# Two value transposes of a window-attention kernel share a PSUM bank, and ScalarE copies out every second pair

## The chip, the cores and the metric

The kernel runs on all 8 cores of one Trainium2 chip. Each core handles 4 of the 32 sequences, and the cores exchange nothing. The metric is the device time of the slowest core, in microseconds (us).

## The reference

Each sequence has 2048 tokens of width 1024. The layer is a "macaron": half a mixture-of-experts stage, windowed attention, and the other half.

```python
x = x + 0.5 * ffn(layernorm(x))          # 8 experts, the best one counts, gate = its probability
x = x + attn(layernorm(x))               # 16 heads of 64, blocks of 128 queries, window of 3 blocks
x = x + 0.5 * ffn(layernorm(x))

# attn, per query block of 128 and head
qkv = x @ w_qkv                          # 1024 -> 3 * 1024
scores = q @ k.T * 64 ** -0.5            # keys of the block before, this one and the next
attn = softmax(where(abs(ki - 128 - qi) <= 128 and in_range, scores, -inf))
out = (attn @ v) @ w_proj + b_proj
```

## The kernel before

A core works through its 4 sequences one after another. A sequence is 16 blocks of 128 tokens, and it passes three phases.

- Phase A, the first expert stage: 8 passes over the 16 blocks, one for each expert, with 16 matmuls of 512 columns for each block (L475).
- Phase B, attention: 8 groups of two blocks. `qkv_group(g)` computes q, k and v of blocks 2g and 2g+1; after it `attn_block(b)` runs for each block whose right neighbour is ready. That is block 0 after group 0, blocks 2g-1 and 2g after group g, and block 15 too after group 7.
- Phase C, the second expert stage, as phase A with 7 passes.

The program is a list of steps in one written order. Each engine replays its own steps in that order; it never takes a later step ahead of one that waits. Between engines, a step waits for semaphore counts: `PEs`, `DVs` and `ACs` count what TensorE, VectorE and ScalarE have finished. A wait that is covered by an earlier wait on the same semaphore is left out (`last_wait`). On VectorE and ScalarE the replay also puts a drain ahead of a step that touches a name used in the last 10 steps, unless a drain has stood since.

What happens in `qkv_group`, around the change:

- For f = 0 to 23, eight matmuls of 256 columns (L651) fill a PSUM bank, `PS` bank f % 2. f = 0 to 7 is q, 8 to 15 is k, 16 to 23 is v, numbered fv = 0 to 7. The weights come by DMA in six loads of 1 MB, four f each, on SyncE's queue.
- For each fv the bank, which holds v transposed for two blocks and two heads, is copied to `vfeat`: by VectorE (L701) for even fv, by ScalarE (L707) for odd fv. TensorE then transposes its two halves of 128 columns into `PT` (L321, in `transpose128`), one into each of the two banks of `PT`, and VectorE copies each out to `vtok` (L324). After that TensorE goes on to the matmuls of the next f.
- The group's result is the set of all its copies (`all_ev`); the scores of the attention block wait for it.

What follows the group's last transposes: for a block b of 1 or more, `ln_stats(b - 1)` is written ahead of `attn_block(b)`. It is the layernorm of the block before, for phase C: two `bn_stats` (L333, L337) and a `bn_aggr` (L340) on VectorE, two small activations on ScalarE (`lnv` L344, `inv` L349), and the normalising step on VectorE (`xn_st`, L354). Then come the block's scores on TensorE (L762), the exponentials on ScalarE (`ekm`, L771 and L777, one for each head), masks on VectorE (L796), and the product with `vtok` on TensorE (L820). Block 0 has no `ln_stats` ahead of it.

The transposes of a layernorm or of the attention output go through another helper, `transpose_burst`: four transposes into one bank of `PT` and one copy, by VectorE for bank 0 and by ScalarE for bank 1. Its bank alternates with the counter `trb_rot`; that of `transpose128` alternates with `tr_rot`.

Of the kernel before, what the change touches and what calls it, by code (L numbers as in the profile page):

```python
# [26 lines left out]
R_V = 6  # L27
# [13 lines left out]
def tk(*parts):  # L41
    best = {}
    for p in parts:
        if p is None:
            continue
        if isinstance(p, tuple):
            p = [p]
        for s, v in p:
            if best.get(s, 0) < v:
                best[s] = v  # L50
    return list(best.items())
# [58 lines left out]
def build_nc(n_seq=SEQ_PER_CORE, n_blk=NBLK, phases=("A", "B", "C"), taps=(), b_stop=3):  # L110
# [20 lines left out]
    sch = Sched()  # L131
    PEs = sch.sem("pe")
    DVs = sch.sem("dv")
# [158 lines left out]
    def transpose_burst(srcs, dst_ap, waits, wkey):  # L292
        n = len(srcs)
        bank_i = trb_rot[0] % 2
        trb_rot[0] += 1
        wl = tk(tbank_rel[bank_i], waits, t_ident)
        pt = None
        for j, s_ap in enumerate(srcs):
            pt = sch.emit("tensor",
                          lambda t, ss=s_ap, bb=bank_i, jj=j: t.transpose(  # L300
                              PTh[:, 1024 * bb + 128 * jj: 1024 * bb + 128 * (jj + 1)],
                              ss, ident[:, :]),
                          wl if j == 0 else None,
                          PEs if j == n - 1 else None, 1)
        src_ap = PTh[:, 1024 * bank_i: 1024 * bank_i + 128 * n]
        if bank_i == 0:
            ev = sch.emit("vector",
                          lambda v, d=dst_ap, s2=src_ap: v.tensor_copy(d, s2),
                          tk(pt), DVs, 1, reads=["pt"], writes=[wkey])
        else:  # L310
            ev = sch.emit("scalar",
                          lambda sc, d=dst_ap, s2=src_ap: sc.copy(d, s2),  # L312
                          tk(pt), ACs, 1, reads=["apt"], writes=["a" + wkey])
        tbank_rel[bank_i] = tk(ev)
        return ev

    def transpose128(src_ap, dst_ap, waits, rkey, wkey):
        b = tr_rot[0] % 2
# [247 lines left out]
    for s in range(n_seq):  # L566
# [56 lines left out]
        if "B" in phases:  # L623
# [5 lines left out]
            def qkv_group(g):  # L629
# [7 lines left out]
                for jb in range(6):  # L637
                    sl = qload_i[0] % 2
                    qload_i[0] += 1
                    fbase = 4 * jb  # L640
                    wt = dma_s(wqkv_sb[:, sl, :, :, :],
                               wqc_d[:, fbase:fbase + 4, :, :],
                               tk(wq_rel[sl], qc_box[0]))
                    for fi in range(4):
                        f = fbase + fi
                        bk = f % 2
                        wl = tk(bank_rel[bk], wt, ln2_t[blks[0]], ln2_t[blks[1]])
                        tm = None
                        for k in range(KC):
                            tm = sch.emit("tensor",  # L650
                                          lambda t, kk=k, bb=bk, ss=sl, ii=fi: t.matmul(  # L651
                                              bank(bb, 0, 256),
                                              wqkv_sb[:, ss, ii, kk, :],
                                              xnT[:, kk, 2 * g:2 * g + 2, :],
                                              start=(kk == 0), stop=(kk == KC - 1)),
                                          wl if k == 0 else None,
                                          PEs if k == KC - 1 else None, 1)
                        wq_rel[sl] = tk(wq_rel[sl], tm)
                        if f < 8:
                            eng, sem = (("vector", DVs) if bk == 0  # L660
                                        else ("scalar", ACs))
                            def _cp(d_, s_, dve=(bk == 0)):
                                def f_(e2, d=d_, ss=s_, dv_=dve):
                                    return (e2.tensor_copy(d, ss) if dv_
                                            else e2.copy(d, ss))
                                return f_
                            ev1 = sch.emit(eng, _cp(qT[:, (2 * g) % R_QT, ff, :]
                                                    if False else
                                                    qT[:, (2 * g) % R_QT, f, :],
                                                    bank(bk, 0, 128)),  # L670
                                           tk(tm, qt_rel[(2 * g) % R_QT]), sem, 1,
                                           reads=[f"ps{bk}"], writes=[f"qT:{2*g}"])
                            ev2 = sch.emit(eng, _cp(qT[:, (2 * g + 1) % R_QT, f, :],
                                                    bank(bk, 128, 128)),
                                           tk(qt_rel[(2 * g + 1) % R_QT]), sem, 1,
                                           reads=[f"ps{bk}"], writes=[f"qT:{2*g+1}"])
                            bank_rel[bk] = tk(ev2)
                            all_ev += [ev1, ev2]
                        elif f < 16:
                            eng, sem = (("vector", DVs) if bk == 0  # L680
                                        else ("scalar", ACs))
                            def _cp2(d_, s_, dve=(bk == 0)):
                                def f_(e2, d=d_, ss=s_, dv_=dve):
                                    return (e2.tensor_copy(d, ss) if dv_
                                            else e2.copy(d, ss))
                                return f_
                            ev1 = sch.emit(eng, _cp2(kT[:, (2 * g) % R_KT, f - 8, :],
                                                     bank(bk, 0, 128)),
                                           tk(tm, kt_rel[(2 * g) % R_KT]), sem, 1,
                                           reads=[f"ps{bk}"], writes=[f"kT:{2*g}"])  # L690
                            ev2 = sch.emit(eng, _cp2(kT[:, (2 * g + 1) % R_KT, f - 8, :],
                                                     bank(bk, 128, 128)),
                                           tk(kt_rel[(2 * g + 1) % R_KT]), sem, 1,
                                           reads=[f"ps{bk}"], writes=[f"kT:{2*g+1}"])
                            bank_rel[bk] = tk(ev2)
                            all_ev += [ev1, ev2]
                        else:
                            fv = f - 16
                            if bk == 0:
                                ev = sch.emit("vector",  # L700
                                              lambda v, bb=bk, ff=fv: v.tensor_copy(  # L701
                                                  vfeat[:, ff % 2, :], bank(bb, 0, 256)),
                                              tk(tm, sm_rel.get(("vfeat", fv % 2))), DVs, 1,
                                              reads=[f"ps{bk}"], writes=[f"vf:{fv%2}"])
                            else:
                                ev = sch.emit("scalar",
                                              lambda sc, bb=bk, ff=fv: sc.copy(  # L707
                                                  vfeat[:, ff % 2, :], bank(bb, 0, 256)),
                                              tk(tm, sm_rel.get(("vfeat", fv % 2))), ACs, 1,
                                              reads=[f"aps{bk}"], writes=[f"avf:{fv%2}"])  # L710
                            bank_rel[bk] = tk(ev)
                            trs = []
                            for half, b2 in enumerate(blks):
                                dtv = transpose128(
                                    vfeat[:, fv % 2, 128 * half:128 * (half + 1)],
                                    vtok[:, b2 % R_V, 2 * fv:2 * fv + 2, 0:64],
                                    tk(ev, v_rel[b2 % R_V], t_vones),
                                    rkey="pt", wkey=f"v:{b2}")
                                trs.append(dtv)
                                all_ev.append(dtv)  # L720
                            sm_rel[("vfeat", fv % 2)] = tk((PEs, PEs.count))
                return tk(*all_ev)

# [370 lines left out]
```

How the kernel before makes its waits and increments, by code:

```python
    def replay_engine(self, eng_name, eng):  # L75
        last_wait = {}
        wpos = {}
        rpos = {}
        idx = 0
        cleared_below = -10**9
        WINDOW = 10
        for en, fn, waits, inc, reads, writes in self.steps:
            if en != eng_name:
                continue
            if eng_name in ("vector", "scalar"):
                idx += 1
                hz = max(
                    [wpos.get(r, -10**9) for r in reads]
                    + [max(wpos.get(w, -10**9), rpos.get(w, -10**9)) for w in writes]
                    + [-10**9])
                if hz >= cleared_below and idx - hz <= WINDOW:
                    eng.drain()
                    self.n_drains += 1
                    cleared_below = idx
                for w in writes:
                    wpos[w] = idx
                for r in reads:
                    rpos[r] = idx
            for sem, val in waits:
                if last_wait.get(sem.name, 0) >= val:
                    continue
                eng.wait_ge(sem.handle, val)
                last_wait[sem.name] = val
            inst = fn(eng)
            if inc is not None:
                sem, nn = inc
                inst.then_inc(sem.handle, nn)
```

## Time and profile before

| | us |
|---|---|
| median of 3 runs | 7817.88 |
| lowest and highest run | 7744.11 and 8095.36 |
| the profiled execution | 7744.11 |
| its span on the slowest core (core 7) | 7742.6 |

The profiled execution is also the lowest of the three runs. Its span, from the first to the last instruction of the slowest core, is 1.5 us shorter than its time. In the views, PE is TensorE's matmuls, PEld its weight loads, DVE is VectorE, ACT is ScalarE, SP is SyncE. A timeline row gives the start in us, the time that it took, engine, line, operation, output<-inputs, shapes and count, and in brackets how long the engine was idle before it and what it had waited for.

### The profile page before, as it was taken

Reading aid. Unit: us, or ns where it says so; the run is one execution under the profiler, and the core shown is the slowest. Engines: PE = TensorE matmul, PEld = TensorE weight load, DVE = VectorE, ACT = ScalarE, POOL = GpSimd, SP = SyncE. Lnnn points to the kernel's source line nnn. Section 1 sums busy time; section 2 is a strip of 40 time slices with the busy share of each in tenths; the row PEclk is TensorE's granted clock in tenths of the full one; section 3 lists DMA queues with packets and bytes.
Section 4 is the critical chain, followed back from the end, with each engine's and each line's share of the span. In section 5 each row is a group of like instructions: output and inputs, shape, how many; then the busy total and the mean of one; then the engine's idle time right before and its main releaser. Section 6 shows DMA issues by size and latency. Waiting matters only on the chain.

```text
span 7742.6 us, 102936 instructions; the slowest of 8 cores (7681.7 to 7742.6 us)
## 1 busy us (share of the span) xinstructions
PE 5978.8 (77%) x33414; PEld 3078.7 (40%) x33414; DVE 2759.4 (36%) x8327; ACT 2178.5 (28%) x4737; POOL 73.7 (1%) x143
## 2 busy tenths in 40 slices
PE   2898666599789765669969976657996996666799
PEld 1344334344334433434424444333442444433344
DVE  2323333432432334343243233344324323333422
ACT  1222222322322222222332222222232222222223
POOL 0000000000000000000000000000000000000000
PEclk9899776699889866779979987677997997776799
DMA  6112111011411211101231121110222122111012
GB/s 131 22 37 73 55 66 66 23 33 34 98 30 36 88 49 50 66 23 33 42 90 33 40 81 66 45 54 23 44 60 61 33 44 77 66 66 44 16 40 66
DMA packets 58355, 407.30 MB, mean 53 GB/s; under 512 B 7016, under 2 KB 7016, under 8 KB 23408
## 3 DMA queue, kind: packets, MB, share of 16 engines
q0 software_dynamic: 19680, 159.43, 11.4%
q1 hardware_dynamic: 38160, 241.29, 8.7%
q8 instruction: 288, 4.72, 0.2%
q14 instruction: 227, 1.86, 0.1%
HBM read 520.26 MB, written 39.85 MB: 72 GB/s over the span
## 4 chain that ended last, share of the span: by engine, by line
PE 66%; DVE 9%; ACT 8%; DMA 8%; issue 7%; DVEq 2%; ACTq 0%; SPq 0%; POOL 0%; POOLq 0%
PE PS L475 45%; PE PS L651 8%; PE PS L910 5%; DMA wqkv_sb<-wqc 4%; PE PS L820 4%; PE PT L300 2%; DMA y<-out_st 2%; ACT ekm L771 2%; DVEq L92 1%; ACT ekm L777 1%; DVE mv L337 1%; DVE anorm L851 1%; ACT xnT L312 1%; PE PT L321 1%; DVE vfeat L701 1%
## 5 line engine op out<-in xcount | busy, mean ns | idle before, releaser
L475 PE MATMUL PS<-wexp,xnT 128*128 128x512 bf16 x16384 | 3739.0, 391 | 109.2 <-DMA wexp<-ew 96.5
L475 PEld LDWEIGHTS PS<-wexp,xnT 128*128 128x128 bf16 x16384 | 1627.4, 100 | 2116.0 <-issue 294.7
L495 ACT ACTIVATE ffn_tmp<-PS,pcoef 128x512 bf16<-128x512 f32 x1536 | 1052.8, 687 | 2656.4 <-PE PS L475 2648.4
L502 DVE TENSOR_TENSOR x_sb<-x_sb,ffn_tmp 128x512 bf16<-128x512 bf16 x1536 | 653.3, 425 | 2315.3 <-ACT ffn_tmp L495 2312.9
L651 PE MATMUL PS<-xnT,wqkv_sb 128*128 128x256 bf16 x6144 | 850.5, 299 | 144.6 <-DMA wqkv_sb<-wqc 116.3
L651 PEld LDWEIGHTS PS<-xnT,wqkv_sb 128*128 128x128 bf16 x6144 | 626.7, 106 | 312.5 <-issue 183.6
L762 PE MATMUL PS<-qT,kT 64*128 64x128 bf16 x2944 | 322.0, 272 | 331.7 <-ACT ekm L771 219.8
L483 DVE SCALAR_TENSOR_TENSOR x_sb<-PS,pcoef,x_sb 128x512 bf16<-128x512 f32 x512 | 383.3, 749 | 314.0 <-PE PS L475 313.9
L300 PE MATMUL PT<-ident,xn_st 128*128 128x128 bf16 x1536 | 200.6, 287 | 324.4 <-DVE xn_st L354 216.2
L910 PE MATMUL PS<-wproj_sb,aT 128*128 128x512 bf16 x1024 | 367.3, 538 | 58.7 <-ACT aT L312 58.7
L820 PE MATMUL PS<-vtok,ekm 128*128 128x65 bf16 x2944 | 298.7, 221 | 119.1 <-ACT ekm L771 117.0
L762 PEld LDWEIGHTS PS<-qT,kT 64*128 64x128 bf16 x2944 | 172.7, 109 | 477.7 <-issue 471.9
L344 ACT ACTIVATE lnv<-mva,epsc 128x1 f32<-128x1 f32 x192 | 56.5, 294 | 974.4 <-DVE mva L340 974.4
L820 PEld LDWEIGHTS PS<-vtok,ekm 128*128 128x128 bf16 x2944 | 243.7, 104 | 189.9 <-issue 153.0
L777 ACT ACTIVATE ekm<-PS,zc 128x384 bf16<-128x384 f32 (+1 forms) x512 | 306.3, 598 | 0.0
L300 PEld LDWEIGHTS PT<-ident,xn_st 128*128 128x128 bf16 x1536 | 141.4, 128 | 413.4 <-issue 403.5
L771 ACT ACTIVATE ekm<-PS,zc 128x384 bf16<-128x384 f32 (+1 forms) x512 | 302.1, 590 | 5.5 <-PE PS L762 5.4
L796 DVE TENSOR_TENSOR ekm<-ekm,mhi 128x128 bf16<-128x128 bf16 x960 | 216.1, 225 | 102.0 <-issue 7.3
L300 PE MATMUL PT<-ident,anorm 128*128 128x128 bf16 x512 | 64.8, 306 | 239.9 <-DVE anorm L851 232.2
L910 PEld LDWEIGHTS PS<-wproj_sb,aT 128*128 128x128 bf16 x1024 | 128.2, 130 | 283.3 <-issue 255.6
L796 DVE TENSOR_TENSOR ekm<-ekm,mlo 128x128 bf16<-128x128 bf16 x960 | 214.8, 224 | 43.8 <-ACT ekm L771 34.3
L917 DVE TENSOR_TENSOR x_sb<-x_sb,PS 128x512 bf16<-128x512 bf16 x128 | 88.0, 687 | 382.2 <-PE PS L910 382.2
(68 smaller groups left out, 2432.2 us busy)
## 6 DMA issues: line engine op xcount, KB each, us to landing
wqkv_sb<-wqc SPq DMA_DIRECT2D x192, 1024.0 KB, 5.0
wexp<-ew POOLq DMA_DIRECT2D x64, 2048.0 KB, 13.7
y<-out_st SPq DMA_DIRECT2D x64, 512.0 KB, 6.2
x_sb<-x POOLq DMA_DIRECT2D x64, 256.0 KB, 6.7
wqkv_sb<-wqkv POOLq DMA_DIRECT2D x6, 1024.0 KB, 14.3
wqc<-wqkv_sb SPq DMA_DIRECT2D x6, 1024.0 KB, 8.7
wproj_sb<-wproj POOLq DMA_DIRECT2D x1, 2048.0 KB, 18.3
ident<-identd SPq DMA_DIRECT2D x1, 32.0 KB, 1.8
```

The costliest lines, as they stand in the source:

```text
L300: lambda t, ss=s_ap, bb=bank_i, jj=j: t.transpose(PTh[:, 1024 * bb + 128 * jj: 1024 * bb + 128 * (jj + 1)], ss, ident[:, :]),
L475: lambda t, kk=k, bb=bk, ff=fh: t.matmul(bank(bb), xnT[:, kk, b, :], wexp[:, parity, kk, 512 * ff:512 * (ff + 1)], start=(kk == 0), stop=( ...
L483: lambda v, bb=bk, ff=fh: v.scalar_tensor_tensor(x_sb[:, b, 512 * ff:512 * (ff + 1)], bank(bb), pcoef[:, b, e:e + 1], x_sb[:, b, 512 * ff: ...
L495: lambda sc, bb=bk, ss=sl: sc.activation(ffn_tmp[:, ss, :], bank(bb), AF.Copy, bias=0.0, scale=pcoef[:, b, e:e + 1]),
L502: lambda v, ss=sl, ff=fh: v.tensor_tensor(x_sb[:, b, 512 * ff:512 * (ff + 1)], x_sb[:, b, 512 * ff:512 * (ff + 1)], ffn_tmp[:, ss, :], op= ...
L651: lambda t, kk=k, bb=bk, ss=sl, ii=fi: t.matmul(bank(bb, 0, 256), wqkv_sb[:, ss, ii, kk, :], xnT[:, kk, 2 * g:2 * g + 2, :], start=(kk == ...
L762: kk=kb, ff=fc: t.matmul(bank(bb, 128 * ii, 128), kT[ps, kk % R_KT, ff, :], qT[ps, b % R_QT, ff, :], start=True, stop=True),
L771: lambda sc, bb=bkA, ss=2 * pslot, nn=nch: sc.activation(ekm[:, ss, 0:128 * nn], bank(bb, 0, 128 * nn), AF.Exp, bias=zc[:, :], scale=0.125),
L777: lambda sc, bb=bkA + 1, ss=2 * pslot + 1, nn=nch: sc.activation(ekm[:, ss, 0:128 * nn], bank(bb, 0, 128 * nn), AF.Exp, bias=zc[:, :], sca ...
L796: lambda v, s2=ss2, ii=i, mm=m: v.tensor_tensor(ekm[:, s2, 128 * ii:128 * (ii + 1)], ekm[:, s2, 128 * ii:128 * (ii + 1)], mm[:, :], op=ALU ...
L820: kk=kb, s0=(j == 0), s1=(j == nch - 1): t.matmul(bank(bb, oo, 65), ekm[:, eslot[hh], 128 * ii:128 * (ii + 1)], vtok[:, kk % R_V, hh, :], ...
L910: lambda t, kk=k, bb=bk, ff=fh: t.matmul(bank(bb), aT[:, pp, kk, :], wproj_sb[:, kk, 512 * ff:512 * (ff + 1)], start=(kk == 0), stop=(kk = ...
```

## The change

A new helper, `transpose_burst_multi`, takes pairs of source and destination. It transposes all sources into one bank of `PT`, with one wait ahead of the first and one semaphore count after the last, and then copies each out on its own: all by VectorE if the bank is 0, all by ScalarE if it is 1. The v part of `qkv_group` calls it with the two halves in place of two calls of `transpose128`. The bank now comes from `trb_rot`, which moves on by one for each fv. All other users move it on by two or four between groups, so that even fv get bank 0 and odd fv bank 1.

```diff
+    def transpose_burst_multi(pairs, waits, wkey):
+        n = len(pairs)
+        bank_i = trb_rot[0] % 2
+        trb_rot[0] += 1
+        wl = tk(tbank_rel[bank_i], waits, t_ident)
+        pt = None
+        for j, (s_ap, _) in enumerate(pairs):
+            pt = sch.emit("tensor",
+                          lambda t, ss=s_ap, bb=bank_i, jj=j: t.transpose(
+                              PTh[:, 1024 * bb + 128 * jj: 1024 * bb + 128 * (jj + 1)],
+                              ss, ident[:, :]),
+                          wl if j == 0 else None,
+                          PEs if j == n - 1 else None, 1)
+        evs = []
+        for j, (_, d_ap) in enumerate(pairs):
+            s2 = PTh[:, 1024 * bank_i + 128 * j: 1024 * bank_i + 128 * (j + 1)]
+            if bank_i == 0:
+                evs.append(sch.emit("vector",
+                                    lambda v, d=d_ap, ss=s2: v.tensor_copy(d, ss),
+                                    tk(pt), DVs, 1, reads=["pt"],
+                                    writes=[f"{wkey}:{j}"]))
+            else:
+                evs.append(sch.emit("scalar",
+                                    lambda sc, d=d_ap, ss=s2: sc.copy(d, ss),
+                                    tk(pt), ACs, 1, reads=["apt"],
+                                    writes=[f"a{wkey}:{j}"]))
+        tbank_rel[bank_i] = tk(*evs)
+        return evs
...
-                            trs = []
-                            for half, b2 in enumerate(blks):
-                                dtv = transpose128(
-                                    vfeat[:, fv % 2, 128 * half:128 * (half + 1)],
-                                    vtok[:, b2 % R_V, 2 * fv:2 * fv + 2, 0:64],
-                                    tk(ev, v_rel[b2 % R_V], t_vones),
-                                    rkey="pt", wkey=f"v:{b2}")
-                                trs.append(dtv)
-                                all_ev.append(dtv)
+                            evs_v = transpose_burst_multi(
+                                [(vfeat[:, fv % 2, 128 * half:128 * (half + 1)],
+                                  vtok[:, b2 % R_V, 2 * fv:2 * fv + 2, 0:64])
+                                 for half, b2 in enumerate(blks)],
+                                tk(ev, v_rel[blks[0] % R_V], v_rel[blks[1] % R_V],
+                                   t_vones),
+                                wkey=f"v:{2*g}")
+                            all_ev += evs_v
```

## Rows read from the trace of the kernel before

**Rows 1.** The eight cores: span and mean granted TensorE clock (1.00 is full).
```profile
core 3: 7681.7 us, clock 0.844
...
core 7: 7742.6 us, clock 0.835
```

**Rows 2.** By stage: us, busy PE, PEld, DVE, ACT, POOL; PE clock, DMA share, GB/s.
```profile
298.00:685.00 387.00, 387.00 (x1794) 175.26 (x1792) 114.74 (x226) 115.40 (x168) 3.69 (x7) 1.00 0.19 39
685.00:1580.00 895.00, 552.84 (x4039) 351.77 (x4037) 347.18 (x1326) 246.44 (x702) 0.53 (x1) 0.71 0.17 57
```

**Rows 3.** Waits, all of core 7: total us, times, longest us.
```profile
PE PS L762 <- ACT ekm L771: 219.8, 65, 5.2
...
PE PS L762 <- DVE vtok L324: 15.5, 32, 0.5
```

**Rows 4.** Groups by line and shape: count, busy us, mean ns; idle before them.
```profile
L324 DVE COPY vtok<-PT 128x128 bf16<-128x128 bf16 x512 | 93.7, 224 | 260.5 <-PE PT L321 259.3 <-issue 0.9
...
L321 PE MATMUL PT<-ident,vfeat 128*128 128x128 bf16 x512 | 82.5, 225 | 165.7 <-DVE vfeat L701 87.3 <-ACT vfeat L707 78.0
...
L312 ACT COPY aT<-PT 128x512 bf16<-128x512 bf16 x64 | 37.4, 585 | 88.2 <-PE PT L300 88.2
...
L665 ACT CAST qT<-PS 128x128 bf16<-128x128 f32 x256 | 55.6, 269 | 275.1 <-PE PS L651 275.0
```

**Rows 5.** Timeline, group 1: an odd fv, then an even fv, full clock.
```profile
793.55 0.34 PE L321 MATMUL PT<-ident,vfeat 128*128 128x128 bf16 x2 [0.61 <-ACT vfeat L707]
...
793.74 1.03 PE L651 MATMUL PS<-xnT,wqkv_sb 128*128 128x256 bf16 x8
...
795.45 0.27 PE L321 MATMUL PT<-ident,vfeat 128*128 128x128 bf16 x2 [0.68 <-DVE vfeat L701]
...
795.56 1.03 PE L651 MATMUL PS<-xnT,wqkv_sb 128*128 128x256 bf16 x8
795.77 0.36 DVE L324 COPY vtok<-PT 128x128 bf16<-128x128 bf16 x2 [0.47 <-PE PT L321]
```

**Rows 6.** The same timeline on: fv 7, the end of group 1, and attention block 1.
```profile
797.20 0.34 PE L321 MATMUL PT<-ident,vfeat 128*128 128x128 bf16 x2 [0.61 <-ACT vfeat L707]
797.52 0.36 DVE L324 COPY vtok<-PT 128x128 bf16<-128x128 bf16 x2 [1.39 <-PE PT L321]
797.80 0.68 DVE L333 BATCH_NORM_STATS2 mv<-x_sb 128x6 f32<-128x512 bf16 x1
...
798.03 0.52 PE L762 MATMUL PS<-qT,kT 64*128 64x128 bf16 x12 [0.49 <-DVE vtok L324]
...
799.78 0.29 ACT L344 ACTIVATE lnv<-mva,epsc 128x1 f32<-128x1 f32 x1 [2.73 <-DVE mva L340]
...
800.36 0.56 ACT L771 ACTIVATE ekm<-PS,zc 128x384 bf16<-128x384 f32 x1
...
801.06 1.89 PE L762 MATMUL PS<-qT,kT 64*128 64x128 bf16 x12 [2.52 <-ACT ekm L771]
```

**Rows 7.** Timeline at the end of group 0, whose block has no layernorm ahead.
```profile
731.64 0.40 PE L762 MATMUL PS<-qT,kT 64*128 64x128 bf16 x8 [0.49 <-DVE vtok L324]
732.01 0.47 ACT L771 ACTIVATE ekm<-PS,zc 128x256 bf16<-128x256 f32 x1 [1.34 <-PE PS L762]
```

**Rows 8.** Timeline at the end of a group of the fourth sequence.
```profile
6749.89 0.68 DVE L333 BATCH_NORM_STATS2 mv<-x_sb 128x6 f32<-128x512 bf16 x1
...
6751.87 0.29 ACT L344 ACTIVATE lnv<-mva,epsc 128x1 f32<-128x1 f32 x1 [2.73 <-DVE mva L340]
```

**Rows 9.** Timeline, copies of k by ScalarE in pairs; then the v matmuls at lower clock.
```profile
713.10 0.43 ACT L685 CAST kT<-PS 128x128 bf16<-128x128 f32 x2 [1.45 <-PE PS L651]
...
782.24 1.87 PE L651 MATMUL PS<-xnT,wqkv_sb 128*128 128x256 bf16 x8
```

**Rows 10.** Behind group 1, columns as in rows 2.
```profile
800.00:802.00 2.00, 0.65 (x6) 0.39 (x7) 1.19 (x6) 1.92 (x6) 0.00 (x0) 1.00 0.36 143
...
804.00:806.00 2.00, 2.00 (x22) 1.68 (x21) 0.68 (x4) 0.22 (x1) 0.00 (x0) 0.50 0.00 0
```

## The prediction

> **What bounds the kernel now.** I read the cores first, then busy time by stage, then the waits, and last the timeline where the changed code stands. The eight cores run the same program and differ by 61 us, the longer span going with the lower mean clock [rows 1]. By stage, the expert phases keep TensorE busy for all of their time at full clock, while in the attention phase it is busy for 553 of 895 us at a mean granted clock of 0.71, so part of it at the lower of its two levels, 1.2 GHz (0.50), and part at 2.4 GHz (1.00) [rows 2]. The change touches the attention phase alone, and there TensorE waits. The waits name two places next to the changed code: the scores wait for the last `vtok` copy 32 times, once for each of 8 groups in 4 sequences, and later scores wait for the first exponentials 65 times, 219.8 us in all [rows 3].
>
> The timeline says why the second one is long. Behind group 1, scores start at 798.03, but the first exponential starts at 800.36 and TensorE then sits idle for 2.52 us [rows 6]. Behind group 0, where no layernorm comes first, the exponential follows the start of the scores by 732.01 - 731.64 = 0.37 us [rows 7]. The difference is ScalarE's own order: `lnv` and `inv` are written ahead of the exponentials, and `lnv` waits for VectorE's statistics. VectorE starts these at 797.80, right behind the two copies of fv 7, though their input, the output of an earlier attention block, was done before the group began. So the chain here is copies of fv 7, statistics, `lnv`, `inv`, exponential, scores: VectorE's in-order queue, not TensorE.
>
> **The change, part by part.**
>
> *The copies of fv 7 leave VectorE (main term).* With even fv on bank 0 and odd fv on bank 1, fv 7 goes to ScalarE. VectorE's last work in the group is now the pair of fv 6, which before started at 795.77 [rows 5]. Both copies now wait for the second transpose, which starts 0.05 us after the first (0.27 us for two [rows 5], 0.22 for one [rows 4]), so the pair starts at 795.82. Statistics start 797.80 - 797.52 = 0.28 us after the start of the copies ahead of them [rows 6]: 796.10. From there to `lnv` it takes 799.78 - 797.80 = 1.98 us [rows 6], so `lnv` could start at 798.08.
>
> ScalarE must be free by then. Its two copies of fv 7 start when the transposes end, 797.20 + 0.27 = 797.47, plus about 0.10 for the signal (VectorE's first copy starts 797.52 - 797.20 = 0.32 us after the start of a transpose of 0.22 [rows 4, 6]): 797.57. The trace has no copy of 128x128 from `PT` by ScalarE. Its nearest row is a 128x128 copy from `PS` at 269 ns, and a pair of these takes 0.43 us [rows 4, 9], so the second starts 0.16 us after the first. I take these: copies end at 798.00, the next instruction can start at about 797.89. The upper end is the row with the same source and four times the columns, 585 ns [rows 4], one strictly behind the other: copies end at 797.57 + 1.17 = 798.74. A price below 0.16 us a copy would gain nothing, since the statistics then decide.
>
> With the chosen price the scores start 0.15 us after the last copy (798.03 against 797.52 + 0.36 = 797.88 [rows 6]), at 798.15, 0.12 later than before. They would allow the exponential at 798.15 + 0.37 = 798.52. The layernorm decides: `lnv` 798.08 plus 800.36 - 799.78 = 0.58 [rows 6] gives 798.66. The exponential starts 800.36 - 798.66 = 1.70 us earlier. The exponentials, masks and products behind it hang on one another, and so does the next group: its weight loads are issued when matmuls of the group before or its own are done, so they move too. Groups 1 to 7 of 4 sequences are 28 such places; in the fourth sequence the statistics and `lnv` stand at the same 1.98 us [rows 8]. 28 x 1.70 = 47.6 us less. By the upper end, `lnv` starts at 798.74, the exponential at 799.32, and it is 28 x 1.04 = 29.1 us.
>
> The Trainium skill (VectorE: DVE Perf Modes, the section on the TRN2 errata) speaks against the exchange itself: it gives a copy out of PSUM fewer fixed cycles on VectorE than on ScalarE, and for 128 columns its table comes to about 250 ns on ScalarE as an estimate. The trace agrees in direction, 224 against 269 ns [rows 4]. By the page's figure the copies would end 0.02 us sooner and the sum would stay, as the statistics decide.
>
> *The group 0 blocks (a loss).* No layernorm stands ahead, so the 0.12 us of later scores stay on the path: 4 x 0.12 = 0.5 us more; by the upper end, scores at 798.74 + 0.15, so 4 x 0.86 = 3.4 us more.
>
> *One wait in place of two on odd fv.* Before, on odd fv, each transpose waits for VectorE's copy of the pair before, beside ScalarE's `vfeat`; on even fv one newer VectorE count covers all. It shows: the matmuls behind an odd pair start 793.74 - 793.55 = 0.19 us after it, behind an even pair 795.56 - 795.45 = 0.11 us [rows 5]. The change makes odd pairs like even ones: 0.08 us for fv 1, 3 and 5 of 32 groups, 96 x 0.08 = 7.7 us less. TensorE bounds this stretch and waits for no load in it [rows 5]. The bounds are 0 and 7.7; I take 7.7. For fv 7 it is in the 797.47 above.
>
> *At nothing.* The copies of fv 0 to 6 end within the next 1.03 us of matmuls [rows 5]: two on either engine take 0.36 to 0.43 us [rows 5, 9]. With the upper price of 1.17 us on ScalarE they would still be hidden, since its next `vfeat` copy is an f further on. Dropping half of the drains and one of two semaphore counts on TensorE touches only idle time. No DMA is issued or moved.
>
> **The sum.** 7744.1 - 47.6 + 0.5 - 7.7 = 7689.3 us. It is made against the profiled execution's own time, 7744.1, the lowest of three; their median stands 73.8 us above it. With the worse bounds it is 7744.1 - 29.1 + 3.4 = 7718.4.
>
> **The rivals.**
>
> *A, the clock keeps its level.* Shortly after the 2.52 us in which TensorE was idle the granted clock fell from 1.00 to 0.50, and the 22 matmuls in 804 to 806 ran at the low level, with TensorE busy throughout [rows 10]. With 1.7 us less idle, it might stay high for that product: at most half of some 2.5 us, 28 x 1.25 = 35 us, 7654. Against it: TensorE is idle for 342 us of the stage in each sequence [rows 2], and the change takes some 12 us out of that. The Trainium skill (TensorE: Matmul & The Clock Gate, Part 1) has the clock at half rate by default and released by activity. By that rule less idle time can only help; rows 10 agree with it so far as the fall follows the idle time.
>
> *B, the clock falls in the v part.* Every shift of the work moves where the level changes. In the v part eight matmuls take 1.87 us at the low level and 1.03 at the high one [rows 5, 9]. If seven of the eight steps of each group fell to the low level, it would be 32 x 7 x 0.84 = 188 us more, 7877, slower than before. It outweighs the gain from 54.8 / 32 = 1.7 us a group, two more steps at the low level. Nothing in the change makes TensorE idler there, which speaks against it.
>
> *C, the gain does not arrive.* If something that the timeline does not show holds ScalarE or the scores until 800 us, only the wait on odd fv is saved: 7744.1 - 7.7 = 7736. For it: 65 waits are named after exponentials and only 28 are those of this change, so exponentials are late for other reasons too [rows 3]. Against it: with no layernorm, nothing else holds the exponential back [rows 7].
>
> *D, ScalarE's copies are dear.* They take the place of the statistics as what `lnv` waits for: 7718, as worked out.
>
> **How the numbers follow.** Forecast 0.66, A 0.08, B 0.05 (with its smaller forms), C 0.10, D 0.11. Clock and chance alone set equal cores up to 61 us apart [rows 1], so the forecast's own range is 7640 to 7740. That takes in C and D. Runs of the kernel before lie above its profiled one, by 74 us at the median; the high end is therefore the forecast and D plus about 70: 7790. The low end, 7640, is A less 14. B is left out. About 2% (155 us) is what a measurement of this kernel can tell from no change. The forecast, A, C and D are all within it: 0.7% for the forecast. Faster by over 2% would need A three times over, 0.05; slower by over 2% B in full and more, 0.03; within, 0.92.
>
> **What would show each step.** In the changed kernel's timeline VectorE's statistics start about 2 us before the scores instead of 0.2 us, next to ScalarE's copies. The first exponential stands about 1.5 us after the last transpose pair's start where it was 3.16 us; TensorE's idle time ahead of the later scores falls from 2.52 to about 0.8 us, and the total of that wait from 219.8 to about 170 us. L324's idle time shrinks and a ScalarE copy of `vtok` appears, 256 times, near 0.27 us. Matmuls behind odd pairs start 0.11 us after them. I am wrong if the statistics start early and the exponential does not, if ScalarE's copies take 0.5 us or more, or if the mean clock of the attention phase leaves 0.70 by more than 0.02.

## The result, and the profile after

| | before | changed |
|---|---|---|
| median of all runs, us | 7939.91 (14 runs) | 7767.1 (13 runs) |
| lowest and highest, us | 7726.51 and 8359.98 | 7675.29 and 8342.73 |
| the profiled execution, us | 7744.11 | 7686.07 |
| its span on the slowest core, us | 7742.6 | 7684.5 |

The ratio of changed to before is 0.9937, with a 95% interval from 0.9917 to 0.9957: 0.6% faster, within the 2% that count as no change. The two profiled executions differ by 7744.1 - 7686.1 = 58.0 us; the sum of the prediction had 54.8.

In many executions, of every kernel here, the cores of one die or both ran at a lower mean clock and took up to 9.5% longer; the medians hold these executions, the ratio leaves them out, and the experiments are compared below by the dies that were spared.

In the rows of after, line numbers behind the new helper are 28 or 29 higher: L333 is now L362, L344 L373, L651 L680, L762 L790, L771 L799. L325 is the transposes of the new helper, L335 its copies by VectorE, L340 those by ScalarE. This is the timeline of the changed kernel, core 5, at the end of group 1, the place of [rows 5, 6]:

```profile
797.27 0.27 PE L325 MATMUL PT<-ident,vfeat 128*128 128x128 bf16 x2 [0.61 <-ACT vfeat L736]
797.33 0.81 PEld L680 LDWEIGHTS PS<-xnT,wqkv_sb 128*128 128x128 bf16 x8
797.38 1.03 PE L680 MATMUL PS<-xnT,wqkv_sb 128*128 128x256 bf16 x8
...
799.47 0.36 DVE L335 COPY vtok<-PT 128x128 bf16<-128x128 bf16 x2 [0.52 <-PE PT L325]
799.75 0.68 DVE L362 BATCH_NORM_STATS2 mv<-x_sb 128x6 f32<-128x512 bf16 x1
...
800.85 0.27 PE L325 MATMUL PT<-ident,vfeat 128*128 128x128 bf16 x2 [0.61 <-ACT vfeat L736]
801.21 0.44 ACT L340 COPY vtok<-PT 128x128 bf16<-128x128 bf16 x2 [0.51 <-PE PT L325]
...
801.73 0.29 ACT L373 ACTIVATE lnv<-mva,epsc 128x1 f32<-128x1 f32 x1
...
801.90 0.52 PE L790 MATMUL PS<-qT,kT 64*128 64x128 bf16 x12 [0.78 <-ACT vtok L340]
...
802.33 0.58 ACT L799 ACTIVATE ekm<-PS,zc 128x384 bf16<-128x384 f32 x1
...
803.05 1.74 PE L790 MATMUL PS<-qT,kT 64*128 64x128 bf16 x12 [0.63 <-ACT ekm L799]
```

Read it against [rows 6]. The statistics start 799.75, behind the copies of fv 6 and before fv 7 is even transposed, 2.15 us ahead of the scores. The first exponential stands at 802.33 - 800.85 = 1.48 us behind the start of the last transpose pair, where it was 800.36 - 797.20 = 3.16. TensorE's idle time ahead of the later scores is 0.63 us, and was 2.52. Behind an odd pair the matmuls now start 797.38 - 797.27 = 0.11 us after it; it was 0.19 [rows 5].

The waits of the whole core show the same (total us, times, longest; before in [rows 3]):

```profile
PE PS L790 <- ACT ekm L799: 167.8, 64, 4.9
...
PE PS L790 <- ACT vtok L340: 21.5, 28, 0.8
```

And the groups by line, with the new copies (count, busy us, mean ns, idle before them):

```profile
L340 ACT COPY vtok<-PT 128x128 bf16<-128x128 bf16 x256 | 55.8, 271 | 66.2 <-PE PT L325 66.2
...
L335 DVE COPY vtok<-PT 128x128 bf16<-128x128 bf16 x256 | 46.1, 224 | 68.5 <-PE PT L325 68.5
```

The wait for exponentials fell by 219.8 - 167.8 = 52.0 us, that for the last copies grew from 15.5 to 21.5 us. Half of the 512 copies moved to ScalarE and take 271 ns there.

### The profile page after: what moved, and what is told of

Same layout as the page of the kernel before. It is cut to its first block, busy times and chain, and to the rows that moved or that the text cites. A ratio compares the mean times of both kernels' runs of the same rounds, so it can differ in the third digit from the quotient of the medians.

```text
span 7684.5 us, 102328 instructions; the slowest of 8 cores (7634.3 to 7684.5 us)
## 1 busy us (share of the span) xinstructions
PE 5951.2 (77%) x33414; PEld 3067.4 (40%) x33414; DVE 2714.0 (35%) x8071; ACT 2235.1 (29%) x4993; POOL 73.7 (1%) x143
## 4 chain that ended last, share of the span: by engine, by line
PE 67%; DVE 9%; ACT 8%; DMA 8%; issue 7%; DVEq 2%; ACTq 0%; SPq 0%; POOL 0%; POOLq 0%
PE PS L504 45%; PE PS L680 8%; PE PS L938 5%; DMA wqkv_sb<-wqc 4%; PE PS L848 4%; PE PT L300 2%; DMA y<-out_st 2%; ACT ekm L799 2%; ACT ekm L805 1%; DVE anorm L879 1%; DVEq L92 1%; ACT xnT L312 1%; DVE mv L366 1%; PE PT L325 1%; PE PS L790 1%
## 5 line engine op out<-in xcount | busy, mean ns | idle before, releaser
L680 PE MATMUL PS<-xnT,wqkv_sb 128*128 128x256 bf16 x6144 | 843.2, 297 | 149.1 <-DMA wqkv_sb<-wqc 121.9
L680 PEld LDWEIGHTS PS<-xnT,wqkv_sb 128*128 128x128 bf16 x6144 | 623.7, 106 | 313.7 <-issue 187.6
L790 PE MATMUL PS<-qT,kT 64*128 64x128 bf16 x2944 | 317.1, 269 | 293.3 <-ACT ekm L799 167.8
L790 PEld LDWEIGHTS PS<-qT,kT 64*128 64x128 bf16 x2944 | 171.3, 108 | 437.4 <-issue 432.4
L373 ACT ACTIVATE lnv<-mva,epsc 128x1 f32<-128x1 f32 x192 | 56.5, 294 | 893.4 <-DVE mva L369 891.3
L799 ACT ACTIVATE ekm<-PS,zc 128x384 bf16<-128x384 f32 (+1 forms) x512 | 303.1, 592 | 2.6 <-PE PS L790 2.2
```

The lines of the kernel that those rows point to most:

```text
L680: lambda t, kk=k, bb=bk, ss=sl, ii=fi: t.matmul(bank(bb, 0, 256), wqkv_sb[:, ss, ii, kk, :], xnT[:, kk, 2 * g:2 * g + 2, :], start=(kk == ...
L790: kk=kb, ff=fc: t.matmul(bank(bb, 128 * ii, 128), kT[ps, kk % R_KT, ff, :], qT[ps, b % R_QT, ff, :], start=True, stop=True),
L799: lambda sc, bb=bkA, ss=2 * pslot, nn=nch: sc.activation(ekm[:, ss, 0:128 * nn], bank(bb, 0, 128 * nn), AF.Exp, bias=zc[:, :], scale=0.125),
```

## The experiments

Three theories were put against each other.

- **Q**, the queue: the gain comes because VectorE's in-order queue no longer has the copies of fv 7 ahead of the layernorm statistics, for which ScalarE's exponentials wait in line.
- **W**, the waits: it comes from merged waits and counts on TensorE.
- **L**, the load: it comes from VectorE having less to do in general.

Each kernel was run beside the kernel before on the same chip. The table takes, for each execution, the dies whose four cores had a mean granted clock of 0.833 or more on average, and of each such die the median span of its cores. Its numbers are the means of these over n dies, and the range of the difference is two standard errors. With the line drawn at 0.830 instead, the differences move by 4 us at most, but for the statistics issued early, where one more die makes it -42 (±23). "Exponential" is the usual time from the start of the last transpose pair of groups with a layernorm behind them to the first exponential, in the kernel's own trace.

| kernel | n | us | before, n | us | difference | exponential |
|---|---|---|---|---|---|---|
| before, unedited | 21 | 7729.6 | 20 | 7730.7 | -1 (±6) | 3.16 |
| changed kernel, twice | 8 | 7672.9 | 10 | 7738.6 | -66 (±10) | 1.48 |
| | 8 | 7664.5 | 20 | 7730.7 | -66 (±5) | 1.48 |
| shared bank, all copies on VectorE, three times | 7 | 7713.4 | 9 | 7735.5 | -22 (±9) | 3.21 |
| | 3 | 7717.4 | 10 | 7738.6 | -21 (±16) | |
| | 5 | 7706.0 | 20 | 7730.7 | -25 (±8) | 3.21 |
| only the copies of fv 7 on ScalarE | 9 | 7678.6 | 9 | 7735.5 | -57 (±5) | 1.41 |
| statistics issued early | 6 | 7683.7 | 9 | 7735.5 | -52 (±6) | 1.25 |
| changed, statistics wait for fv 7 | 7 | 7722.9 | 9 | 7735.5 | -13 (±8) | 3.41 |
| before, layernorm deferred | 8 | 7584.9 | 10 | 7738.6 | -154 (±19) | 1.25 |
| changed, layernorm deferred | 9 | 7585.5 | 10 | 7738.6 | -153 (±18) | 1.48 |

### All copies on VectorE

```diff
 # in transpose_burst_multi
-            if bank_i == 0:
+            if True:
                 evs.append(sch.emit("vector", ...
```

> The two transposes share a bank and one wait, as in the change, but VectorE makes all copies to vtok. Theory Q (the gain is VectorE's queue: the statistics no longer stand behind the copies of fv 7): the first exponential stays about 3.2 us behind the last transpose pair, and only the saved wait on odd fv remains, 96 x 0.08 = 7.7 us less, so a ratio of 0.999. Rival W (the merged waits and counts on TensorE are the gain): nearly all of it stays, ratio 0.994. Rival L (VectorE is relieved of work in general): ratio 1.000.

Measured: 22 us less. The timeline of core 1 has the statistics behind the copies of fv 7 again, and the long wait is back:

```profile
803.48 0.27 PE L325 MATMUL PT<-ident,vfeat 128*128 128x128 bf16 x2 [0.61 <-ACT vfeat L736]
803.86 0.36 DVE L335 COPY vtok<-PT 128x128 bf16<-128x128 bf16 x2 [1.39 <-PE PT L325]
804.13 0.68 DVE L362 BATCH_NORM_STATS2 mv<-x_sb 128x6 f32<-128x512 bf16 x1
...
806.69 0.56 ACT L799 ACTIVATE ekm<-PS,zc 128x384 bf16<-128x384 f32 x1
...
807.40 0.37 PE L790 MATMUL PS<-qT,kT 64*128 64x128 bf16 x2 [2.52 <-ACT ekm L799]
```

So W is not the main gain: two thirds of it went with the engine of the copies. But 22 us is more than the 8 of the saved waits. It was run twice more, the second time beside a trace of the kernel before from the same chip.

> Shared bank and one wait, all copies on VectorE, a second time: its undisturbed dies were 22 us shorter than those of the kernel before, where the saved waits of the v part explain 8. If the rest is chance of the clock, this time it comes out near 8 us (ratio 0.999) and the profiled attention phases differ from before by about 2 us each; if merged waits save more than the timeline shows, 22 us again.

> Shared bank and one wait, all copies on VectorE, beside a trace of the kernel before from the same chip. By the timeline each v part is 0.24 us shorter and the span behind it 0.05 longer: 6 to 8 us less. If 20 us less come again, the traces of the two show in which part of the attention phase they lie.

21 and 25 us less: it is no chance of one call. Between the traces of the two kernels on one chip, over all cores and groups, the v part (first v matmul to the start of the last transpose pair) is 15.24 against 15.47 us, as expected, and at its shortest 14.21 against 14.48. That is 32 x 0.23 = 7 us. The attention blocks are as long as before (3 us less of 1852). The q and k part, where the program is the same, takes 20.74 against 21.03 us a group, but this is no finding: the first trace of the kernel before has 20.85, and single cores of one trace differ by over 1 us. In all, these two traces differ by 12 us in mean span, where the table has 25. Some 13 to 18 us of the table's difference are therefore not explained by the instruction order, and stay open.

### Only the copies of fv 7 on ScalarE

```diff
 # transpose128 gets on_act=False; where it is set, the copy out of PT is
+            dt_ = sch.emit("scalar",
+                           lambda sc, d=dst_ap, bb=b: sc.copy(d, tbank(bb)),
+                           tk(pt), ACs, 1, ...)
...
-                                    rkey="pt", wkey=f"v:{b2}")
+                                    rkey="pt", wkey=f"v:{b2}", on_act=(fv == 7))
```

> The kernel before with one edit: the two copies of fv 7 are made by ScalarE, those of fv 0 to 6 by VectorE, and the transposes keep their own banks and waits. Theory Q: the first exponential follows the last transpose pair by about 1.5 us instead of 3.16, 28 x 1.65 = 46 us less, ratio 0.994, most of the change's gain with a quarter of its moved copies. Rival W: ratio 1.000. Rival L: a quarter of the gain, ratio 0.998.

Measured: 57 us less, with the exponential at 1.41 us. A quarter of the moved copies brings nearly all of the change's gain, so L falls. The exponential is a little earlier than in the changed kernel, where VectorE's copies of fv 6 wait for the second transpose and the statistics behind them start that much later. This is the timeline of core 3:

```profile
909.23 0.34 PE L321 MATMUL PT<-ident,vfeat 128*128 128x128 bf16 x2 [0.61 <-ACT vfeat L713]
909.53 0.44 ACT L325 COPY vtok<-PT 128x128 bf16<-128x128 bf16 x2 [0.45 <-PE PT L321]
...
910.05 0.29 ACT L350 ACTIVATE lnv<-mva,epsc 128x1 f32<-128x1 f32 x1
...
910.11 0.62 PE L768 MATMUL PS<-qT,kT 64*128 64x128 bf16 x12 [0.55 <-ACT vtok L325]
...
910.63 0.56 ACT L777 ACTIVATE ekm<-PS,zc 128x384 bf16<-128x384 f32 x1
```

### Statistics issued early, copies left alone

```diff
                 for jb in range(6):
+                    if jb == 4 and g >= 1:
+                        bs = 2 * g - 2
+                        st3_pre[bs] = ln_stats(bs, x2_done[bs])
```

> The kernel before with one edit: the layernorm statistics that stand behind a group's v part (those of blocks 0, 2, ... 12) are issued ahead of its v matmuls instead. No copy changes its engine, no wait is merged. Theory Q: the exponential then waits for the scores alone, 1.20 us behind the last transpose pair as in group 0 before, 28 x 1.96 = 55 us less at best, up to 0.5 us a group of it lost where the statistics hold up the first vfeat copy: ratio 0.993 to 0.995. Rivals W and L: ratio 1.000, since nothing they name is changed.

Measured: 52 us less, a ratio of 0.993, though no copy moved and no wait was merged. It is the plainest test of Q: most of the gain from nothing but the order of VectorE's and ScalarE's steps. It pays for it in the v part, where the first transposes now start 2.15 us after the first v matmul on the mean, and 1.79 before: there the moved statistics stand ahead of the first `vfeat` copy. The timeline of core 7, at the end of group 1, has scores and exponential as group 0 had them [rows 7]:

```profile
803.53 0.34 PE L321 MATMUL PT<-ident,vfeat 128*128 128x128 bf16 x2 [0.61 <-ACT vfeat L711]
803.85 0.36 DVE L324 COPY vtok<-PT 128x128 bf16<-128x128 bf16 x2 [1.40 <-PE PT L321]
804.36 0.52 PE L766 MATMUL PS<-qT,kT 64*128 64x128 bf16 x12 [0.48 <-DVE vtok L324]
804.78 0.58 ACT L775 ACTIVATE ekm<-PS,zc 128x384 bf16<-128x384 f32 x1 [1.39 <-PE PS L766]
```

### The changed kernel with the old wait put back

```diff
-                        st3 = ln_stats(bprev, x2_done[bprev])
+                        st3 = ln_stats(bprev, tk(x2_done[bprev], qkv_evt[2 * g]))
```

> The changed kernel with one wait added: VectorE's statistics ahead of an attention block wait for ScalarE's copies of fv 7. Theory Q: that puts them back where they were, and a bit later, as ScalarE's copies end later: the exponential stands about 3.6 us behind the last transpose pair, 28 x 2.1 = 59 us more than the changed kernel, ratio to the kernel before about 1.001. Rivals W and L: the gain stays, ratio 0.994.

Measured: 13 us less than before on its chip. The changed kernel had 66 less on two other chips, so the wait costs 53 us (expected 59; by the measured exponential, 28 x (3.41 - 1.48) = 54). Only one wait was added. By the timeline nothing of the change should be left here, so these 13 us (±9) are of the same unexplained kind as above. Core 1:

```profile
797.63 0.44 ACT L340 COPY vtok<-PT 128x128 bf16<-128x128 bf16 x2 [0.51 <-PE PT L325]
798.17 0.69 DVE L362 BATCH_NORM_STATS2 mv<-x_sb 128x6 f32<-128x512 bf16 x1 [1.92 <-ACT vtok L340]
...
800.67 0.56 ACT L799 ACTIVATE ekm<-PS,zc 128x384 bf16<-128x384 f32 x1
```

Its last transpose pair starts at 797.27, so the exponential is 3.40 us behind it. The gain of the copies' move goes when the statistics are late, with all else of the change in place.

### The layernorm moved away from the exponentials

If the exponentials wait in ScalarE's line behind `lnv`, the better cure is to take `lnv` out of that place in every attention block.

```diff
-                        st3 = ln_stats(bprev, x2_done[bprev])
...
 # in attn_block, for each half of the heads
+                    if weave is not None and half == 0:
+                        weave("stats_a")       # statistics, lnv, inv: behind the masks
                     tmh = {}
...
-                    if weave is not None:
-                        weave(half)
+                    if weave is not None and half == 1:
+                        weave("transposes")    # all eight, and the router
...
                     x2e += evh
+                    if weave is not None and half == 0:
+                        weave("stats_b")       # the normalising step
```

> The kernel before with the layernorm of the block before taken out from ahead of every attention block: its statistics, lnv and inv are issued behind the masks of the first eight heads, the normalising step behind their output, and its eight transposes in one go behind the product of the last eight heads. The v part is untouched. Theory Q (ScalarE's exponentials stand in line behind lnv, which waits for VectorE): the first exponential follows the last transpose pair by 1.2 us in all groups, and the same wait ahead of the second block of each group, some 4 us in 36 places, goes too: 28 x 1.96 + 36 x 3.5 = 180 us less at best, 120 to 180 with what the moved steps cost in their new places, ratio 0.977 to 0.985. If the exponentials are held up by something else, ratio 1.00.

> The changed kernel with the same move of the layernorm. Theory Q: with no statistics behind the v part, it no longer matters on which engine the copies of fv 7 run; of the change only the saved waits (8 us less) and ScalarE's later signal to the scores (32 x 0.2 = 6 us more) are left, so it equals the kernel before with the same move within 10 us, ratio 0.977 to 0.985 to the kernel before. If the change has a gain of its own beside the statistics, it stays 40 to 50 us ahead of it.

> The changed kernel once more, on the same chip and beside the same runs of the kernel before as the next three. By the working of the prediction its cores should be 55 us shorter than before, ratio 0.993. It is the yardstick for the other runs.

Measured beside each other: 154, 153 and 66 us less. Both parts of Q's forecast came in. First, the deferred kernel gains more than twice what the change does, a ratio of 7584.9 / 7738.6 = 0.980, since the wait at the second block of each group goes too. Its waits, core 6, against [rows 3]:

```profile
PE PS L771 <- ACT ekm L780: 39.3, 64, 0.6
...
PE PS L771 <- DVE vtok L324: 15.9, 32, 0.9
```

The total of waits for exponentials fell from 219.8 to 39.3 us, the longest from 5.2 to 0.6. Second, with the layernorm out of the way, the change is worth nothing: 7585.5 with it, 7584.9 without, a difference of 1 us (±24). The traces have two small effects that cancel: the shorter v parts (some 8 us, by the shortest of each) and an exponential 0.23 us later behind each of 28 groups (6 us). Here is the deferred kernel's first half of an attention block; the statistics fill the time in which VectorE waits for the product with v:

```profile
902.35 0.58 ACT L780 ACTIVATE ekm<-PS,zc 128x384 bf16<-128x384 f32 x1 [1.39 <-PE PS L771]
...
905.90 2.42 PE L831 MATMUL PS<-vtok,ekm 128*128 128x65 bf16 x24 [0.94 <-ACT ekm L780]
906.79 0.69 DVE L336 BATCH_NORM_STATS2 mv<-x_sb 128x6 f32<-128x512 bf16 x1
...
908.78 0.29 ACT L347 ACTIVATE lnv<-mva,epsc 128x1 f32<-128x1 f32 x1 [2.55 <-DVE invl L849]
```

This is the version that beats both kernels.

### The kernel before and the changed one, again

> The kernel before, unedited, treated as if it were an experiment, for a trace from the same chip as the next two. Kernels with only small edits came out 12 to 17 us better, by undisturbed dies, than the timeline accounts for. If that is chance or the chip's own, this one gives a ratio of 1.000 and its attention phases, 755.5 us each in the first trace, are as much longer here as those of the other two; if not, it too comes out some 12 us ahead of its own other runs.

> The changed kernel beside the same: 55 us less than the kernel before by the timeline, up to 66 us if the runs so far hold.

The kernel before, run as if it were an experiment, came out 1 us (±6) from its other runs, with a ratio of 0.9999 and an interval from 0.998 to 1.0018. So the comparison shows no bias on this chip, where the kernel with all copies on VectorE still came out 25 us shorter. The changed kernel came out 66 us shorter again.

## Why the prediction was right or wrong

**The level of the forecast was wrong, not its change.** The working is a difference, 54.8 us or 0.7%, and the ratio above is 0.63% less. But the point on record, 7689.3 us, was made from the profiled execution's 7744.1, which the text itself called the lowest of three, 73.8 us under their median. Against the median of 7817.88 that point reads as 1.6% less, more than double what was measured. The step that failed is the base of the sum, "made against the profiled execution's own time": the 73.8 us stand in it and are used for the high end of the range, yet not carried into the point. With it the sum is 7817.9 - 54.8 = 7763 us; the median of the changed kernel's 13 runs was 7767.1. That closeness is partly luck, as medians of so few runs move: the kernel before had 7817.88 over 3 runs and 7939.91 over 14.

**The copies of fv 7 (47.6 us): right, in cause and size.** Forecast, the exponential 1.70 us earlier at 28 places; measured 3.16 - 1.48 = 1.68, in the place shown. 28 x 1.68 = 47.0. Three kernels tie it to the statistics: early statistics bring most of it without the copies' move, late ones take it away with it, and with the layernorm deferred it is gone.

**The price of ScalarE's copy: right.** 269 ns was chosen and 271 measured; the pair takes 0.44 us. The upper end, 585 ns, was far off. The Trainium skill (VectorE: DVE Perf Modes, the section on the TRN2 errata) comes to about 250 ns as an estimate, 8% below the trace; it is right that VectorE is the quicker of the two, with 224 ns.

**The scores' start: under-sized, at no cost.** The scores were to start 0.15 us after the end of ScalarE's second copy. At the end of group 1 they start 801.90 - (801.21 + 0.44) = 0.25 us after it. It is not ScalarE's signal that is slow: in the kernel with only fv 7 on ScalarE they start 910.11 - (909.53 + 0.44) = 0.14 us after its copies. The difference is a second wait. In the changed kernel TensorE has not yet waited for VectorE's copies of fv 6, and waits for both engines ahead of the scores; in the other kernel its transposes of fv 7 had waited for VectorE already. These are the semaphore waits of TensorE's sequencer there (count, ns each, start of the first and the last in us), the changed kernel first:

```profile
L102 PEldq EVENT_SEMAPHORE  x2: 51/51/51, 801.7 to 801.8; - x2
...
L102 PEldq EVENT_SEMAPHORE  x1: 51/51/51, 910.0 to 910.0; - x1
```

It holds at every group on every core of every trace: with one wait ahead of the scores 0.14 to 0.15 us, whichever engine made the copies, with two 0.25 to 0.26 us. Groups 0 of the changed kernel have one wait, and there the exponential is 0.12 us later than before, as forecast. At the other 28 places the layernorm decides, so the second wait costs nothing.

**Odd fv (7.7 us): right.** The start behind an odd pair went from 0.19 to 0.11 us, and the shortest v part from 14.48 to 14.21 us, three times 0.08 and a little. It is the same thing as above, one wait on TensorE in place of two.

**The clock (rival A): its gain did not come; what the table has beyond the timeline stays open.** By the timeline 55 us were due, and the table has 66. The traces of the two kernels say where the time went. These are means over 16 cores of each kernel (the dies of the table in the two traces of the kernel before and the three of the changed one), in us a core. The attention blocks run from the start of a group's last transpose pair to the next group's first q matmul.

| stage | before | changed | difference | by the timeline |
|---|---|---|---|---|
| v parts, 32 | 493.5 | 485.7 | -7.9 | -7.7 |
| q and k parts, 32 | 670.1 | 663.5 | -6.6 | 0 |
| attention blocks behind groups 0 to 6 | 1850.8 | 1813.3 | -37.5 | -39.8 |
| all else | 4706.1 | 4701.1 | -5.0 | -6.7 |

In the attention blocks equal cores of a trace differ least (standard deviation 2 to 7 us, and 4 to 15 in the other stages). There 24 of the 28 places lie, 24 x 1.68 - 4 x 0.12 = 39.8 us by the timeline, and 37.5 are measured. Most of the up to 35 us of rival A would have come out of these same blocks. The traces differ by 57 us in all.

In the first sequence the attention phase has 0.72 where it had 0.71 [rows 2], within the 0.02 around 0.70 that the prediction set. The mean clock of the whole kernel did rise: 0.839 in the changed kernel and 0.836 in the kernel before (32 and 80 cores of the last call). Among those 80 cores of one and the same kernel, span falls by 47 us for each 0.01 of mean clock (least squares), which would make 0.003 worth about 14 us. But this is a correlation, no run changed the clock and nothing else, and the rise is in part the gain itself: in the blocks above, the time at the low level fell by 34 us, and that alone lifts the mean by 0.001. So the 11 us between table and timeline are not shown to be the clock's. The core rows of the first traces have the higher mean too, after against [rows 1]:

```profile
core 2: 7641.9 us, clock 0.841
core 3: 7657.5 us, clock 0.841
core 4: 7663.0 us, clock 0.839
core 5: 7684.5 us, clock 0.839
```

The Trainium skill (TensorE: Matmul & The Clock Gate, Part 1) has activity release the clock's throttle; a kernel with less idle time at a higher mean clock agrees, and the kernel before with the layernorm deferred goes further on the same way, 0.843. The kernel with all copies on VectorE has 0.8368 against 0.8361, worth 3 us by the same slope, so it does not explain its 13 to 18 us either.

**Rivals B, C and D** did not come. The v part did not fall to the low level (15.13 against 15.37 us on the mean of 32 groups and 8 cores). Nothing else held the exponential. ScalarE's copies were not dear.

## What to carry to other kernels

When an engine's queue is in order, ask of each step not only what it costs but what stands behind it and who waits for that: here 0.36 us of copies on VectorE, which had to wait for the last transposes, held back statistics that were ready long before, and with them exponentials on ScalarE 3 us later. A change that seems to be about transposes and copies may work only by moving one step out of such a line, and then the direct edit, issuing the late step elsewhere, gives nearly the same or more (52 and 154 us here, against 66). And when the sum is a difference, put it on the median that will be measured, not on the execution that happened to be profiled.

## What the hardware showed beyond that

A pair of 128x128 copies from PSUM takes 0.36 us on VectorE and 0.44 us on ScalarE, and TensorE's scores start 0.15 us after the end of either. A second semaphore wait ahead of them, on a count reached long before, makes it 0.25 us. Eight equal cores of one kernel spread over 61 us, and among 80 cores a mean clock 0.01 lower went with 47 us more. For effects under 1% means over some ten dies told kernels apart where single times did not, and the length of one stage in the traces was sharper still.
